# A common item sequence and its engines chosen anew, with fewer first blank products and 23 blanks at waits

## The chip, the cores and the metric

The program runs on all 8 cores of one Trainium2 chip, each on its own sequence of 256 tokens, with no exchange between cores. The metric is the device time of the slowest core in microseconds. A core has TensorE (PE, matrix products, with weight loads shown as PEld), VectorE (DVE), ScalarE (ACT), GpSimd (POOL) and SyncE (SP, which only issues transfers here).

## What is computed

Two layers, each a gated cross attention and a gated feed-forward part. Per core the tokens are x (256 x 128) and the memory is ctx (256 x 128); there are 16 heads of width 8.

```python
x = x + tanh(g_xattn[0]) * attention_L0(layernorm(x), ctx, ctx)      # causal, scale 1/sqrt(8)
x = x + tanh(g_ffn[0]) * ffn_L0(layernorm(x), weight, scale, bias)   # rows rounded to fp8, then one 128x128 product
x = x + tanh(g_xattn[1]) * attention_L1(layernorm(x), ctx, wq, wk, wv, wo, rel_bias)   # bias by distance, not causal
x = x + tanh(g_ffn[1]) * ffn_L1(layernorm(x), wg, w1, w3)            # 8 experts, the best 2 by gate, silu(h1) * h3
```

## The kernel before

The work is cut into 476 small items, and one list, TOKENS (line 45 on), names them in a common sequence. Each engine walks the list and takes the items whose home it is, in the list's order. A suffix such as `@dve` or `@pool` moves one item to another engine than HOME says, and `+n` puts n blank products (128 x 256, line 892) ahead of a PE item, after it has taken its PSUM bank. Every item waits on semaphores for just what it reads, so the list sets the order on each engine and nothing else. No engine but PE has more than its own queue: an item that waits holds up all that stand behind it on that engine.

The names: c is the block of 128 query tokens (0 or 1), layer is the first number after the name. `q0stat`, `x1s`, `x2s`, `x3s` are layer norm statistics, `pow` is the power -1/2 on POOL. `q0d`, `qhi`, `qrest`, `qmid`, `qlow` split a query block into bf16 pieces, `qdup` repeats one; `k0hi`, `k0rest`, `k0mid`, `k0low`, `k0dup` do so for the keys, and `k1...` for the layer 1 keys, which `k1p` makes. `kT` (line 908) and `qT` (918) turn keys and queries, `kc` and `qc` (809 on DVE, 401 on ACT) copy the turned ones out of PSUM. `F` (943, 945, 947) is the first score product, `M` (736, DVE) the row maxima, `T`/`B` turn and copy the maxima, `G` (967, 970) is the second score product, `E` (475, ACT) the exponential, `W` the causal cut in layer 0 (564, POOL) and the product with the bias table `ebias` in layer 1 (570 on POOL, 842 on DVE). `V` (989) multiplies by the values, `OC` copies, `OT` turns and `AT` divides. `x1` (859), `x2` (866), `x3` (872) and `y` (878) are the four sums with the residual. `xd` and `fp8` round rows to fp8 ahead of `qzT`, `qzc` and `ff`; `dec` unpacks the fp8 weight in 7 steps. `xsw` is the row's factor for x2. `aT`, `x3T`, `x3p`, `lg`, `h1`, `h3`, `th`, `si`, `ev`, `dg`, `acc` are the last projection, the gates and the experts of layer 1. `z0` and `z1` clear halves of the key tiles.

PSUM has eight banks in four families, taken in turn: S (2) for F, E (2) for G, C (3) for turns and small products, O (1) for V and acc. A PE item waits until the item that had its bank has been copied out.

The bias table is made on the chip: `rmax`, `tabT`, `tabtr`, `tab`, `distp`, `dist` give a vector per head by distance. SP writes it to memory (`distw`) and reads it back spread as `ebias` in four transfers (table0 to table3, of four heads each, 768 KB each). Item W of layer 1 with unit u waits for table u // 2. PE starts with WARM blank products of 512 columns (line 1110), which need nothing but the cleared tile `blank`.

Of the kernel before, what the change touches and what calls it, by code (L numbers as in the profile page):

```python
# [49 lines left out]
F.0.0.0 dist qc.0.0.1 v0.1 kc.0.1.0.0@dve qc.0.1.0@act z1.0 M.0.0.0 F.0.0.3 fc M.0.0.3 dec.0 kc.0.1.0.1 gates qT.0.1.1  # L50
qc.0.1.1@act F.0.0.1 M.0.0.1 T.0.0.0 B.0.0.0 dec.1 T.0.0.3 F.0.0.2 M.0.0.2 z1.1 G.0.0.0 T.0.0.1 k1hi B.0.0.3@dve
F.0.1.0 B.0.0.1 kT.0.1.1 F.0.1.2 M.0.1.0 E.0.0.0 k1rest.1@pool G.0.0.1 M.0.1.2 kc.0.1.1.0 T.0.0.2 B.0.0.2 dec.2
G.0.0.3 E.0.0.1 kc.0.1.1.1 dec.3 F.0.1.3 M.0.1.3 W.0.0.0 V.0.0.0 F.0.1.1 M.0.1.1 E.0.0.3 W.0.0.1 G.0.0.2 F.0.1.7
k1rest.0@pool E.0.0.2 dec.4 T.0.1.1 V.0.0.1 T.0.1.0 M.0.1.7 W.0.0.2 B.0.1.0@dve B.0.1.1@dve F.0.1.6 OC.0.0.0
k1mid.0@act M.0.1.6 dec.5 F.0.1.4 V.0.0.2 OT.0.0.0 AT.0.0.0.0 M.0.1.4 W.0.0.3 dec.6 V.0.0.3 G.0.1.3 OC.0.0.1 F.0.1.5
consts AT.0.0.0.1 G.0.1.2 E.0.1.3 M.0.1.5 OT.0.0.1 AT.0.0.1.0 AT.0.0.1.1 T.0.1.3 E.0.1.2 B.0.1.3 G.0.1.1 T.0.1.2 x1.0
k1low.0@pool E.0.1.1 W.0.1.3 W.0.1.2 G.0.1.0 x1s.0.0 B.0.1.2@dve x1s.0.1 E.0.1.0 kT.1.0.1 v1p kT.1.0.0 W.0.1.1 xd.0.0
x1s.0.2 G.0.1.4 W.0.1.0 kc.1.0.1.0 pow.1.0 kc.1.0.1.1 xd.0.1 E.0.1.4 xd.0.2 G.0.1.5 xd.0.3 fp8.0.0 fp8.0.1 fp8.0.2
fp8.0.3 V.0.1.0 v1c wqp V.0.1.1 fp8.0.4 kc.1.0.0.1@dve G.0.1.6 qzT.0 qzc.0@dve E.0.1.5 G.0.1.7 wqc@dve x1b.0@dve
kc.1.0.0.0 OC.0.1.0 ff.0 xsw.0 x2.0 x2s.0.0 W.0.1.5 x2s.0.1 x2s.0.2 W.0.1.4 V.0.1.2 OT.0.1.0 x2T.0 E.0.1.6 W.0.1.6  # L60
x2c.0@dve AT.0.1.0.0 E.0.1.7 W.0.1.7 k1mid.1@act pow.2.0 AT.0.1.0.1 V.0.1.3 OC.0.1.1 q1p.0 qhi.1.0@act qrest.1.0
OT.0.1.1 qdup.1.0 k1low.1@pool kT.1.1.0 qmid.1.0@act kT.1.1.1 kc.1.1.0.0 AT.0.1.1.0 AT.0.1.1.1 kc.1.1.0.1 x1.1
qlow.1.0@pool x1s.1.0 x1s.1.1 xd.1.0 xd.1.1 qT.1.0.0 kc.1.1.1.0 qc.1.0.0@act xd.1.2 xd.1.3 fp8.1.0 x1s.1.2@pool
pow.1.1 xsw.1 fp8.1.1 fp8.1.2 woT F.1.0.0 kc.1.1.1.1 F.1.0.1 qT.1.0.1 woTg qc.1.0.1@act M.1.0.0 fp8.1.3@pool
fp8.1.4@pool M.1.0.1 F.1.0.2 M.1.0.2 qzT.1 F.1.0.3 qzc.1 T.1.0.0 B.1.0.0 ff.1 M.1.0.3 F.1.0.5 G.1.0.1 E.1.0.1 x1b.1
x2.1 x2s.1.0 x2s.1.1 x2s.1.2 pow.2.1 x2T.1 M.1.0.5 G.1.0.0 F.1.0.6 x2c.1 q1p.1 E.1.0.0 qhi.1.1@act M.1.0.6 qrest.1.1
T.1.0.1 B.1.0.1 W.1.0.1 F.1.0.4 F.1.0.7 qdup.1.1 G.1.0.3 qmid.1.1@act E.1.0.3 G.1.0.2 M.1.0.4 T.1.0.2 B.1.0.2 qlow.1.1
qT.1.1.0 E.1.0.2 M.1.0.7 qT.1.1.1 qc.1.1.0 qc.1.1.1 G.1.0.5 E.1.0.5 T.1.0.3 F.1.1.2 G.1.0.4 W.1.0.0 B.1.0.3@dve
F.1.1.3 wogp G.1.0.7 M.1.1.2 M.1.1.3 F.1.1.4 E.1.0.4 W.1.0.3 G.1.0.6 W.1.0.2 E.1.0.7 T.1.1.1 M.1.1.4 F.1.1.5 E.1.0.6
M.1.1.5 W.1.0.6@dve V.1.0.0 F.1.1.1 T.1.1.2 M.1.1.1 F.1.1.0 wogc@dve B.1.1.1 G.1.1.3 W.1.0.5 V.1.0.1 G.1.1.2 wog  # L70
W.1.0.4 M.1.1.0 B.1.1.2 E.1.1.3 E.1.1.2 G.1.1.4 OC.1.0.0@dve F.1.1.6 T.1.1.0 B.1.1.0@dve E.1.1.4 F.1.1.7 M.1.1.7
M.1.1.6 V.1.0.2 G.1.1.1 E.1.1.1 G.1.1.0 W.1.0.7 V.1.0.3 W.1.1.3 OT.1.0.0 E.1.1.0 W.1.1.0@dve W.1.1.2 T.1.1.3
AT.1.0.0.0 OC.1.0.1 B.1.1.3 AT.1.0.0.1 G.1.1.5 E.1.1.5 OT.1.0.1 AT.1.0.1.0 W.1.1.1 AT.1.0.1.1 G.1.1.7 E.1.1.7 G.1.1.6
aT.0 aTc.0 V.1.1.0 W.1.1.5 W.1.1.7@dve x3T.0 x3p.0 x3.0 W.1.1.4 V.1.1.1 x3s.0.0 x3s.0.1 x3c.0 lg.0 E.1.1.6
x3s.0.2@pool OC.1.1.0 pow.3.0 rs3.0.0 lgs.0.0 rank.0.0 h1.0.0 W.1.1.6@dve rank.0.2 rs3.0.1 lgs.0.1 nmr.0 th.0.0
rank.0.1 rank.0.3 V.1.1.2 rs3.0.2 OT.1.1.0 V.1.1.3 h3.0.0 AT.1.1.0.0 si.0.0 ge.0 gk.0 dg.0.0 OC.1.1.1@dve gsum.0.0
h1.0.1 dg.0.1@pool AT.1.1.0.1 ev.0.0 OT.1.1.1 AT.1.1.1.0 th.0.1 AT.1.1.1.1 si.0.1 acc.0.0 aT.1 aTc.1 x3p.1 x3T.1
gsum.0.1 h3.0.1 gsum.0.2 x3.1 x3s.1.0 x3s.1.1 x3s.1.2 pow.3.1 rs3.1.0 x3c.1 lg.1 ev.0.1 lgs.1.0 rank.1.1 lgs.1.1
h1.1.1 rank.1.0 h1.1.0 nmr.1 acc.0.1 rank.1.2 th.1.1 rank.1.3 si.1.1 ge.1 gk.1 th.1.0 si.1.0 y.0 rs3.1.1 dg.1.0 h3.1.0
# [1112 lines left out]
```

## Time and profile before

| | us |
|---|---|
| median of 3 runs | 75.73 (75.58 to 76.15) |
| profiled execution, its own time | 75.57 |
| its span, slowest core (core 5) | 73.8 |
| spans of the eight cores | 71.4 to 73.8 |
| busy on core 5: PE, DVE, ACT, POOL | 62.6, 57.3, 48.2, 44.7 |

The time of an execution is a little more than the span of its slowest core, which runs from the first to the last instruction there. PE is called busy also where its products run at the lower of its two clocks. No engine is busy for the whole span, so the time is set by who waits for whom. The profile's granted clock is 1.00 at 2.4 GHz and 0.50 at 1.2 GHz; in the first microseconds it reads 1.00 although the products run at the lower one, so there the durations are to be read.

### The profile page before, as it was taken

How to read it: one execution, taken by the hardware profiler on the slowest of the kernel's cores; microseconds unless marked ns; L12 is line 12 of the kernel's file. 1: busy time of each engine (PE TensorE's matmuls, PEld its weight loads, DVE VectorE, ACT ScalarE, POOL GpSimd, SP SyncE). 2: the span in 40 equal slices, each digit the busy share in tenths (PEclk: the TensorE clock that was granted, in tenths of full speed). 3: DMA queues.
4: the chain of work that ended last, by engine and by line, in shares of the span. 5: the costliest groups of instructions: out<-in, count | busy, mean ns of one | idle time of the engine just before them, and what ended most of it. 6: DMA issues, size and time to landing. Idle time of an engine off the chain costs nothing.

```text
span 73.8 us, 1988 instructions; the slowest of 8 cores (71.4 to 73.8 us)
## 1 busy us (share of the span) xinstructions
PE 62.6 (85%) x628; PEld 39.5 (53%) x628; DVE 57.3 (78%) x173; ACT 48.2 (65%) x108; POOL 44.7 (60%) x88
## 2 busy tenths in 40 slices
...
DMA packets 6762, 5.30 MB, mean 72 GB/s; under 512 B 1072, under 2 KB 6704, under 8 KB 6752
## 3 DMA queue, kind: packets, MB, share of 16 engines
...
HBM read 5.01 MB, written 0.16 MB: 70 GB/s over the span
## 4 chain that ended last, share of the span: by engine, by line
PE 62%; DVE 22%; issue 7%; ACT 4%; POOL 1%; DVEq 0%; POOLq 0%
PE pO L989 8%; PE pO L1110 7%; PE pS L947 6%; PE pO L1103 5%; DVE qx L736 5%; PE pC L918 3%; PE pE L970 3%; PE pC L1094 3%; PE pS L1088 2%; PE pC L1088 2%; PE pE L1094 2%; PE pC L957 2%; PE pS L945 2%; PE pS L934 2%; PE pS L937 2%
## 5 line engine op out<-in xcount | busy, mean ns | idle before, releaser
L736 DVE TENSOR_REDUCE qx<-pS 128x2 bf16<-128x512 f32 (+1 forms) x28 | 18.8, 691 | 2.2 <-PE pS L943 1.0
L475 ACT ACTIVATE probs<-pE 128x512 f32<-128x512 f32 x24 | 14.1, 598 | 3.4 <-PE pE L970 3.0
L570 POOL TENSOR_TENSOR probs<-probs,ebias 128x512 f32<-128x512 f32 x12 | 14.9, 1271 | 0.9 <-ACT probs L475 0.9
L989 PE MATMUL pO<-probs,vals 128*9 128x128 f32 x224 | 9.1, 274 | 0.1
L564 POOL TENSOR_SCALAR_AFFINE_SELECT probs<-probs 128x256 f32<-128x256 f32 (+1 forms) x12 | 5.8, 488 | 5.0 <-ACT probs L475 4.9
L970 PE MATMUL pE<-qB,kS 128*128 128x128 bf16 x96 | 8.5, 219 | 0.0
L947 PE MATMUL pS<-kS,qA 128*128 128x256 bf16 x32 | 6.7, 302 | 1.0 <-ACT qA L401 0.5
L970 PEld LDWEIGHTS pE<-qB,kS 128*128 128x128 bf16 x96 | 6.0, 97 | 1.7 <-issue 0.8
L1110 PE MATMUL pO<-blank 128*128 128x512 bf16 x12 | 5.3, 632 | 1.4 <-POOL blank L484 1.4
L989 PEld LDWEIGHTS pO<-probs,vals 128*9 128x9 f32 x224 | 4.6, 89 | 3.1 <-issue 1.6
L401 ACT ACTIVATE kS<-pC 64x512 bf16<-64x512 bf16 x10 | 5.9, 590 | 0.3
L538 POOL TENSOR_TENSOR rs<-rs,minus_half 128x1 f32<-128x1 f32 x6 | 3.4, 566 | 4.1 <-DVE rs L652 3.8
L603 POOL TENSOR_SCALAR diag<-idf,gk 128x128 f32<-128x128 f32 x8 | 4.8, 614 | 1.6 <-DVE gk L777 1.6
L918 PE MATMUL pC<-idb,qx 128*128 128x128 bf16 x24 | 3.1, 274 | 2.3 <-POOL qx L558 1.4
L957 PE MATMUL pC<-idb,qx 128*128 128x128 bf16 x32 | 4.3, 219 | 0.5 <-DVE rd L745 0.4
L1103 PEld LDWEIGHTS pO<-ev,diag 128*128 128x128 f32 x32 | 3.9, 191 | 1.4 <-issue 1.4
L401 ACT ACTIVATE qB<-pC 128x256 bf16<-128x256 bf16 x10 | 3.8, 382 | 1.2 <-PE pC L957 1.2
L1103 PE MATMUL pO<-ev,diag 128*128 128x128 f32 x32 | 4.2, 279 | 0.1
L401 ACT ACTIVATE o<-pO 128x256 f32<-128x256 f32 x6 | 2.3, 383 | 2.9 <-PE pO L989 2.9
L947 PEld LDWEIGHTS pS<-kS,qA 128*128 128x128 bf16 x32 | 2.1, 100 | 3.3 <-issue 1.8
L1110 PEld LDWEIGHTS pO<-blank 128*128 128x128 bf16 x12 | 1.6, 144 | 4.2 <-issue 2.8
L918 PEld LDWEIGHTS pC<-idb,qx 128*128 128x128 bf16 x24 | 2.3, 124 | 2.7 <-issue 1.7
...
## 6 DMA issues: line engine op xcount, KB each, us to landing
...
```

What stands on the lines that cost most here:

```text
L401: nc.scalar.activation(dst, src, ACT.Copy, scale=scale).then_inc(sems[counter(kind, *at_)], 1)
L475: nc.scalar.activation(dst, bank("G", *at_)[:, :], ACT.Exp, scale=1.0 if layer else SCALE).then_inc(sems[counter(*item)], 1)
L564: signal(pool.affine_select(out=pu, in_=pu, compare_op=ALU.is_ge, fill=0.0, base=0, pattern=[[0, HG if c == 0 else 2], [1, P]], channel_mu ...
L570: signal(pool.tensor_tensor(probs[1, c][:, u], probs[1, c][:, u], bias_of(c, u), ALU.mult), *item)
L736: signal(v.tensor_reduce(dst, bank("F", layer, c, u)[:, :].rearrange("p (n k) -> p n k", n=len(hs)), AX.X, ALU.max, negate=True), "M", lay ...
L918: last = tr(dst[:, a * P:(a + 1) * P], stack_of(qx[layer], c * H + 8 * hf + 2 * a), idb[:, :])
L947: last = mm(dst[:, j * S:(j + 1) * S], q[:, u, :], k[:, h, :], start=True, stop=True)
L957: last = tr(dst[:, a * P:(a + 1) * P], stack_of(qx[layer], c * H + HG * g + 2 * a), idb[:, :])
L970: last = mm(dst[:, (2 * j + kb) * P:(2 * j + kb + 1) * P], k[:, h, tokens(kb)], q[:, u, :], start=True, stop=True)
L989: last = mm(psum["O", 0][32 * j:32 * j + DH + 1, g * P:(g + 1) * P], vals[layer][:, kb, HG * g + j, :], src, start=(kb == 0), stop=(kb == ...
L1103: last = mm(psum["O", 0][:, 0:D], diag[:, c, t, j, :], ev[:, c, t, j * D:(j + 1) * D], start=(t == 0 and j == 0), stop=(t == 1 and j == 3))
L1110: mm(psum["O", 0][:, :], blank[:, 0:P], blank[:, :], start=True, stop=True)
```

## The change

TOKENS is written anew: the same items in another common sequence, with other suffixes. WARM is 8, not 12. 23 blank products of 256 columns are put at five places: six ahead of kT.0.0.1, six ahead of qT.1.0.0, five ahead of F.1.0.0, two ahead of G.1.1.6 and four ahead of x3T.1. SP reads the table ahead of w1 and w3. The bodies of the items are untouched. The first rows of the list stand here for all of it:

```diff
-WARM = 12
+WARM = 8
-k0hi.0 q0stat.0.0 k0rest.0 q0stat.0.1 k0mid.0@dve k0low.0 q0stat.0.2@pool q0d.0 k0dup.0 kT.0.0.1 v0.0 q0stat.1.0 rmax
+q0stat.0.0 k0hi.0 q0stat.0.1 k0rest.0 q0stat.0.2 v0.0 q0d.0 q0stat.1.0 z0 k0mid.0 pow.0.0 qhi.0.0 q0stat.1.1 qrest.0.0
+qmid.0.0 k0dup.0 k0low.0@pool qlow.0.0 qdup.0.0 kT.0.0.1+6 kc.0.0.1.0 kT.0.0.0 qT.0.0.1 q0d.1 q0stat.1.2@pool k0hi.1
...
             load(dist_d, dist[:, :], "distw")
-            load(w1_s[:, :, :], w1.rearrange("e i o -> i e o"), "ldw1")
             sp.wait_ge(sems["distw"], TOTAL["distw"])
             for g in range(NG):
                 spread = bass.AP(dist_d.tensor, HG * g * 2 * S, [[1, P], [2 * S, HG], [1, W]])
                 load(ebias[:, HG * g:HG * (g + 1), :], spread, f"table{g}")
+            load(w1_s[:, :, :], w1.rearrange("e i o -> i e o"), "ldw1")
             load(w3_s[:, :, :], w3.rearrange("e i o -> i e o"), "ldw3")
```

**Place 1, DVE at the start.** DVE's queue after the clearing of the tiles, before the change (x_s is the input, ctxn the memory, kx0 and qx0 the split keys and queries of layer 0):

```order
L621 CAST kx0<-ctxn 128x16x8
L646 BN_STATS bn0<-x_s 128x6
L624 TENSOR_TENSOR rk0<-ctxn,kx0 128x128
L649 BN_AGGR mv0<-bn0 128x2
L809 CAST kx0<-rk0 128x32x8
L627 TENSOR_TENSOR kx0<-rk0,kx0 128x16x8
L836 TENSOR_SCALAR d0<-x_s,mv0 128x128
L646 BN_STATS bn0<-x_s 128x6
L832 TENSOR_REDUCE rmax<-relT 16x1
L649 BN_AGGR mv0<-bn0 128x2
L621 CAST kx0<-ctxn 128x16x8
L836 TENSOR_SCALAR d0<-x_s,mv0 128x128
```

And with it, from the same place:

```order
L646 BN_STATS bn0<-x_s 128x6
L621 CAST kx0<-ctxn 128x16x8
L649 BN_AGGR mv0<-bn0 128x2
L624 TENSOR_TENSOR rk0<-ctxn,kx0 128x128
L652 TENSOR_SCALAR rs0<-mv0 128x1
L836 TENSOR_SCALAR d0<-x_s,mv0 128x128
L646 BN_STATS bn0<-x_s 128x6
L667 TENSOR_SCALAR qx0<-d0,rs0 128x16x8
L649 BN_AGGR mv0<-bn0 128x2
L670 SCALAR_TENSOR_TENSOR rq0<-d0,rs0,qx0 128x128
L809 CAST qx0<-rq0 128x16x2x8
L674 TENSOR_TENSOR qx0<-rq0,qx0 128x16x8
```

The middle and low pieces of the first keys leave DVE, and all pieces of the first queries (qx0<-d0, rq0, qx0<-rq0) come to stand ahead of the first copy of turned keys.

**Place 2, ACT around dist.** ACT's queue before the change, in the part that leads to the first scores of layer 0 (kS0 are turned keys, vals0 the values, dist the distance vector):

```order
L401 ACTIVATE kS0<-pE1 64x4x128
L401 ACTIVATE kS0<-pE0 64x4x128
L401 ACTIVATE dist<-pC1 16x512
L401 ACTIVATE vals0<-ctxn 128x16x8
L401 ACTIVATE qA0<-pC0 128x512
```

And with it, behind the four exponentials of block 0 and two of block 1 in layer 0, from the copy of an attention output (o0) on:

```order
L401 ACTIVATE o0<-pO0 128x256
L401 ACTIVATE kx1<-rk1 128x32x8
L401 ACTIVATE tab<-pC0 32x16
L401 ACTIVATE qB0<-pC2 128x256
L475 ACTIVATE probs01<-pE0 128x512
L475 ACTIVATE probs01<-pE1 128x512
L401 ACTIVATE dist<-pC0 16x512
L401 ACTIVATE woTg<-pC2,tg 128x128
```

The vector dist moves from ahead of layer 0's first scores to behind the exponentials probs01 of units 2 and 3; tab, just ahead, moves with it.

**Place 3, DVE between x1.0 and x2.0.** DVE's queue from x1.0 on, before the change (bn and mv are statistics, d1 and amax the fp8 rounding):

```order
L859 SCALAR_TENSOR_TENSOR x1<-at0,tg,x_s 128x128
L646 BN_STATS bn1<-x1 128x6
L809 COPY qB0<-pC0 128x256
L649 BN_AGGR mv1<-bn1 128x2
L706 TENSOR_SCALAR d1<-x1,mv1 128x128
L652 TENSOR_SCALAR rs1<-mv1 128x1
L708 TENSOR_REDUCE amax<-d1 128x1
L710 TENSOR_SCALAR floor<-amax 128x1
L712 RECIPROCAL inv<-floor 128x1
L715 TENSOR_SCALAR yq<-d1,inv 128x128
L717 TENSOR_SCALAR mg<-yq 128x128
L719 TENSOR_SCALAR mg<-mg 128x128
```

And with it, from the reciprocal of the rounding scale on (mag, fold and code are the decode steps):

```order
L712 RECIPROCAL inv<-floor 128x1
L689 TENSOR_SCALAR code<-code 128x128
L715 TENSOR_SCALAR yq<-d1,inv 128x128
L691 TENSOR_SCALAR mag<-code 128x128
L717 TENSOR_SCALAR mg<-yq 128x128
L693 TENSOR_SCALAR fold<-mag 128x128
L719 TENSOR_SCALAR mg<-mg 128x128
L695 TENSOR_TENSOR mag<-mag,fold 128x128
L721 TENSOR_TENSOR yq<-yq,mg 128x128
L697 TENSOR_TENSOR mag<-mag,sign 128x128
L723 TENSOR_TENSOR qz<-yq,mg 128x128
L809 COPY o0<-pO0 128x256
```

Five of the seven decode steps now stand between the steps of the rounding of block 0, which depend on each other; before, all seven stood ahead of x1.0.

## Rows read from the trace of the kernel before

**Rows 1.** First line of the page, slowest core.
```profile
span 73.8 us, 1988 instructions; the slowest of 8 cores (71.4 to 73.8 us)
```

**Rows 2.** Spans and granted clock of two other cores.
```profile
core 1: 73.3 us, clock 0.977
core 2: 71.4 us, clock 0.976
```

**Rows 3.** Timeline, core 5: start, duration (us), engine, line, operation, tiles, idle before.
```profile
1.40 5.30 PE L1110 MATMUL pO<-blank 128*128 128x512 bf16 x12 [1.40 <-POOL blank L484]
6.49 0.87 PE L908 MATMUL pE<-idb,kx 128*128 128x128 bf16 x8
...
7.40 0.43 DVE L809 COPY kS<-pE 64x512 bf16<-64x512 bf16 x1 [1.62 <-PE pE L908]
...
8.70 0.43 POOL L558 TENSOR_TENSOR qx<-rq,qx 128x128 bf16<-128x128 f32 x1 [1.87 <-DVE qx L809]
...
12.65 0.70 DVE L736 TENSOR_REDUCE qx<-pS 128x4 bf16<-128x512 f32 x1 [0.86 <-PE pS L943]
```

**Rows 4.** Timeline, core 2: first key turn, first maxima.
```profile
5.41 0.61 PE L908 MATMUL pE<-idb,kx 128*128 128x128 bf16 x8
...
10.65 1.30 DVE L736 TENSOR_REDUCE qx<-pS 128x4 bf16<-128x512 f32 x2 [0.40 <-PE pS L943]
```

**Rows 5.** Page, costliest groups: times executed | busy us, mean ns | idle before, releaser.
```profile
L736 DVE TENSOR_REDUCE qx<-pS 128x2 bf16<-128x512 f32 (+1 forms) x28 | 18.8, 691 | 2.2 <-PE pS L943 1.0
L475 ACT ACTIVATE probs<-pE 128x512 f32<-128x512 f32 x24 | 14.1, 598 | 3.4 <-PE pE L970 3.0
```

**Rows 6.** Timeline, core 5: x1.0, x2.0, F.1.0.0, aT.0 and y.1.
```profile
24.64 0.35 DVE L859 SCALAR_TENSOR_TENSOR x<-at,tg,x_s 128x128 f32<-128x128 f32 x1 [0.54 <-DVE at L748]
...
29.72 0.35 DVE L866 SCALAR_TENSOR_TENSOR x<-pC,xsw,x1b 128x128 f32<-128x128 f32 x1
...
35.50 1.01 PE L947 MATMUL pS<-kS,qA 128*128 128x256 bf16 x4 [0.52 <-ACT qA L401]
...
54.20 0.30 PE L1062 MATMUL pC<-idf,at 128*128 128x128 f32 x1 [0.18 <-DVE at L748]
...
71.50 0.35 DVE L878 SCALAR_TENSOR_TENSOR y<-pO,sc,x 128x128 f32<-128x128 f32 x1 [1.19 <-PE pO L1103]
```

**Rows 7.** Windows: busy us (count) by engine, PEclk, DMA share, GB/s; cores 4, 5.
```profile
33.50:39.90 6.40, 6.14 (x35) 3.99 (x36) 5.62 (x14) 3.93 (x11) 3.00 (x5) 0.50 0.02 6
...
10.30:13.60 3.30, 2.85 (x22) 2.32 (x23) 1.62 (x7) 2.70 (x6) 2.11 (x5) 0.52 0.15 29
...
34.40:37.60 3.20, 2.68 (x17) 1.52 (x15) 2.76 (x10) 2.33 (x5) 1.95 (x5) 0.50 0.01 2
```

**Rows 8.** Starts on core 4 (F.1, aT) and core 1 (key turn, x1).
```profile
L947 PE MATMUL pS<-kS,qA x32: 269/283/422, 33.7 to 48.6; 128*128 128x256 bf16 x32
...
L1062 PE MATMUL pC<-idf,at x2: 273/286/300, 52.5 to 60.5; 128*128 128x128 f32 x2
...
6.50 0.61 PE L908 MATMUL pE<-idb,kx 128*128 128x128 bf16 x8
...
L859 DVE SCALAR_TENSOR_TENSOR x<-at,tg,x_s x2: 350/473/596, 23.4 to 32.5; 128x128 f32<-128x128 f32 x2
```

**Rows 9.** Page, costliest groups: the powers on POOL.
```profile
L538 POOL TENSOR_TENSOR rs<-rs,minus_half 128x1 f32<-128x1 f32 x6 | 3.4, 566 | 4.1 <-DVE rs L652 3.8
```

**Rows 10.** Groups of lines kept apart by shape, DVE: key copies.
```profile
L809 DVE COPY kS<-pC 64x512 bf16<-64x512 bf16 x2 | 0.8, 422 | 0.7 <-PE pC L908 0.7
```

**Rows 11.** Timeline and window, core 5: dist, and the stretch of tables and weights.
```profile
10.85 0.59 ACT L401 ACTIVATE dist<-pC 16x512 f32<-16x512 f32 x1
...
13.10:33.50 20.40, 17.81 (x241) 12.29 (x239) 17.72 (x56) 16.11 (x36) 10.02 (x22) 0.98 0.99 205
```

**Rows 12.** Timeline, core 5, POOL: scaled products begin.
```profile
40.40 8.67 POOL L570 TENSOR_TENSOR probs<-probs,ebias 128x512 f32<-128x512 f32 x7
```

More of the change, by code:

```diff
@@ L50 @@
[L50 to L79, printed above, removed]
@@ L80 @@
-ev.1.0 h3.1.1 rs3.1.2 gsum.1.0 ev.1.1 dg.1.1@pool acc.1.0 gsum.1.1 gsum.1.2 acc.1.1 y.1
+q0stat.0.0 k0hi.0 q0stat.0.1 k0rest.0 q0stat.0.2 v0.0 q0d.0 q0stat.1.0 z0 k0mid.0 pow.0.0 qhi.0.0 q0stat.1.1 qrest.0.0
+qmid.0.0 k0dup.0 k0low.0@pool qlow.0.0 qdup.0.0 kT.0.0.1+6 kc.0.0.1.0 kT.0.0.0 qT.0.0.1 q0d.1 q0stat.1.2@pool k0hi.1
+v0.1@dve k0rest.1 kc.0.0.1.1@dve kc.0.0.0.1@dve pow.0.1 qhi.0.1 qc.0.0.1@act qT.0.0.0 k1p k0mid.1 qc.0.0.0
+k0low.1@pool qrest.0.1 fv kc.0.0.0.0 F.0.0.2 M.0.0.2 F.0.0.3 M.0.0.3 k0dup.1 qmid.0.1@act qlow.0.1@pool k1c rmax
```

34 lines of the change are left out of this document (31 added, 3 removed).

## The prediction, made before the changed kernel was run

> **What bounds the kernel now.** I read the spans of the eight cores first, then the timeline of the slowest core and of the fastest, then the starts of single lines on the other cores, and last the windows with the granted clock. The profiled execution took 75.57 us for a slowest span of 73.8 us (core 5), so 1.77 us lie outside the span; 75.57 is 0.16 below the median of 75.73 [rows 1]. The cores end up to 2.4 us apart on equal work [rows 2]. That spread is made at the start. The blank products of core 5 cost 0.424 us for 512 columns (1.2 GHz) to their end, so the first key turn starts at 6.49; on core 2 it starts at 5.41 [rows 3, 4]. The 1.1 us between them is nearly still there at the first maxima pass.
>
> After the key turn DVE is the engine that all wait for, by its order. Its queue stands 1.62 us at the copy of keys (7.40, kc.0.0.0.1), and the splitting of the queries lies behind that copy: POOL's last query piece comes at 8.70. The keys' second half waits too, and the first row maxima M start at 12.65 [rows 3]. From there to x1.0 (24.64) DVE is nearly full: 12 M of 0.69 us are 8.3 of 12.0 us [rows 3, 5, 6].
>
> From x1.0 to x2.0 (29.72) a serial DVE chain runs, 5.08 us, then 5.78 us through norm, query projection and splitting to F.1.0.0 at 35.50 [rows 6]. From there M and the scaled products fill DVE and POOL; aT.0 is at 54.20, 18.7 us on. The tail, 17.3 us to y.1 at 71.50, is mostly PE's f32 products.
>
> Does the clock set that middle part? Core 4 ran 6.4 us at granted 0.50 (1.2 GHz), core 5 only 3.2 us [rows 7]. Core 4 took 33.7 to 52.5 from F.1.0.0 to aT.0, that is 18.8 us, against 18.7 [rows 6, 8]. Twice the time at the low clock cost 0.1 us: there PE has slack. The early stretch is different. Core 5 had 3.3 us at clock 0.52 from 10.3 on, core 1 none there, and both made the first key turn at 6.5. Core 1 has x1.0 at 23.4, core 5 at 24.6: 1.2 us for a low clock in layer 0 [rows 7, 8].
>
> **Part 1, the start.** Eight blanks of 512 columns and six of 256 are eleven units of 0.424 us at the low clock, not twelve: end at 1.40 + 4.66 = 6.1 on a core like core 5, earlier on one like core 2. Are the keys ready by then? The low piece of k0 is now POOL's, behind the first power of 0.57 us [rows 9]. Keys' rest 4.0, ACT's middle 4.5 to 4.9 behind z0, POOL 5.0 to 5.5: ready at 5.5. So the blanks may still end last, by 0.6 us, but nothing rests on that now: the queries run on DVE meanwhile. Statistics 3.2 to 4.1, power to 5.0, qhi, qrest, qmid, qlow at about 0.3 us each: 6.25, against 9.1 before. DVE then does four short pieces for token block 1 (to 7.1), two key copies of 0.42 (7.95), qhi.0.1, a query copy and qrest.0.1 (0.2 + 0.41 + 0.35): M starts at 9.0. PE is no later: two key turns, two query turns and the 0.7 us of k1p end at about 7.9, F.0.0.2 at 8.4. Gain 12.65 - 9.0 = 3.65 us on core 5, 10.65 - 9.0 = 1.65 on core 2; since the start is no longer PE's, the cores should also draw together.
>
> The Trainium skill has a rule that speaks against fewer blanks: the page "TensorE: Matmul & The Clock Gate", in its part on the clock gate, says that warming is a matter of time under load and not of a number of products, so that real work fills in at the low clock what blanks don't. By it the 16 turns after the blanks would take about 0.107 us each where 0.055 is possible, 0.8 us. The sum above has them at the low clock on such a core already and comes out at DVE's 9.0.
>
> **Part 2, M to x1.0.** Before, this was 12.0 us. DVE now keeps two of seven decode steps ahead of x1.0 (five leave, 1.3 us) and one B copy fewer (0.28). It takes on three key and query copies of 0.42 [rows 10], one OC copy of 0.41 and rmax of 0.16. Net +0.1: 12.1 us, x1.0 at 21.1.
>
> **Part 3, x1.0 to x2.0.** Five decode steps and k1low.1 (0.22 to 0.35 each) are put between dependent steps; half of each fills a gap in the chain, so qz ends 4.2 us after x1.0 where it was 3.5. Then DVE has OC.0.1.0, xsw and two key copies (0.41 + 0.2 + 0.84) in its way before x2.0: 5.6 us, against 5.08. ff needs 0.9 us through PE and ACT in that time and is hidden, if ACT is free. x2.0 at 26.7.
>
> **Part 4, x2.0 to F.1.0.0.** Norm and power are done 2.0 us after x2.0, ACT's qhi at 2.4. DVE has k1low.0, four AT pieces and x1.1 by then, and takes qrest, x1s.1.0, qmid, x1s.1.1, qlow: 3.65. The six blanks ahead of qT.1.0.0 fit before that at the high clock (0.65) and cost 0.4 at the low one. Turn 0.3, copy 0.6, and the key turn with five blanks ahead of F make it 5.0 us, against 5.78. F.1.0.0 at 31.7.
>
> **Part 5, layer 1.** POOL's scaled products fall from 12 to 11, DVE's rise from 4 to 5. DVE's queue to its last M gets one more product (0.6) and loses wogc and a query copy: +0.4 us. In the tail POOL's diagonals move to ACT, which must then do eight of 0.32 us in a row, 2.5 us; they end before acc.1.0 does. The last POOL product waits behind pow.3.0, but its V was already as late before. PE's products are the same; four blanks stand where it waits for ACT's atT anyway. I take -0.2 for x3p ahead of x3T. So 36.0 + 0.2 us from F.1.0.0 to y.1.
>
> **Part 6, the tables.** dist leaves ACT at about 22 in place of 11.4 [rows 11], since tabT, tab and dist stand behind layer 0's exponentials. Before, tables and both weights (4.2 MB) moved in 20.4 us at 205 GB/s [rows 11]. The tables alone, 3.1 MB, need 15.3 us, 3.8 each: 27.4, 31.2, 35.0, 38.8, with the write of dist before them. POOL's first product came 4.9 us after F.1.0.0 [rows 6, 12], so now at 36.6; the first that wants table 2 is third (39.1), the first with table 3 fifth (41.6). Spare: 4.1 and 2.8 us. w1 and w3 land by 44, needed after 50. Cost nothing; the cover is POOL's own queue.
>
> **Sum.** 9.0 + 12.1 + 5.6 + 5.0 + 36.2 = 67.9 for y.1; the end follows 2.3 us later as before: 70.2. A walk that follows one engine at a time misses waits between them; I add 0.3. Span 70.5, time 72.3 us.
>
> **Rivals.**
> A, ACT becomes the bound in layer 0. From OC.0.0.0 (about 19.9) to the end of qzc.0 ACT has 6 exponentials of 0.60 [rows 5] and ten copies of 0.17 to 0.6, 7.3 us in all: 27.2, where I have 25.6. Against it: ACT overlaps the end of one with the start of the next, some 0.1 us each. It gives x2.0 at 27.6 and 73.2.
> B, the low clock catches layer 0 on some core, as on core 5: +1.2 us, 73.5. For it: PE still waits at 6 to 9 us. Against: core 1 escaped it with blanks as long, and six more blanks now stand ahead of the key turn.
> C, the blanks hold the high clock through layer 1 and it does pay: at most half of 3.2 us, 70.7. Cores 4 and 5 speak against.
> D, the other side: the tables come late. Then the third and fifth product on POOL wait, and V, aT and the tail with them. It decides against the change when table 2 lands after 42.5 (39.1 plus the 3.4 gained), which needs dist at 29.5, not 22. Landing at 44 gives 72.3 + 4.9 = 77.2. For it: the whole path of dist is behind x1.0 now; against: 2.8 us of cover and a steady rate.
> E, DVE's new order only moves the wait and layer 1 gives the gain back (+3 us): 75.4, no change. Nothing in its queue counts shows 3 us.
>
> **Chances.** Forecast 0.48, A 0.20, B 0.14, C 0.08, E 0.06, D 0.04. A measurement of this kernel can tell about 1%, 0.76 us. Faster takes the forecast, A, B and C (0.90), less 0.02 for A and B together: 0.88; within 1% 0.07; slower 0.05. The range holds forecast, A, B and C: 70.7 to 74.0.
>
> **What would show it.** Right: first M at 9.0 on every core; cores within about 1 us of each other; x1.0 at 21.1, x2.0 26.7, F.1.0.0 31.7; about 36 us from there to y.1; no wait of POOL on a table. Wrong: M at 10 or later (ACT's z0 or the loads hold the start), qzc.0 long after qzT.0 (A), a clock of 0.5 before 20 us (B), a POOL product waiting for a DMA (D).

## The result, and the profile after

The changed kernel takes 71.15 us (median of 4 runs, 70.14 to 71.74) against 75.72 us (75.58 to 76.15) for the kernel before on the same chip: a ratio of 0.930, with a 95% interval of 0.920 to 0.941. The ratio compares only the faster runs of each kernel (70.14 and 70.88 of the changed one), and the profiled execution below, 71.42 us, is one of the slower ones. The change is faster, as forecast, but by more: the ratio times 75.72 is 70.4 us, 1.9 us under the forecast of 72.3 and under the lower end of the range, 70.7.

The head of the page of after, slowest core (core 1), with the rows that answer to [rows 1, 5, 9]:

```profile
span 69.6 us, 2021 instructions; the slowest of 8 cores (68.0 to 69.6 us)
...
PEclk9999999999999999999999999999999999999999
...
PE 60%; DVE 22%; issue 8%; ACT 4%; POOL 2%; DVEq 0%; ACTq 0%
...
L736 DVE TENSOR_REDUCE qx<-pS 128x2 bf16<-128x512 f32 (+1 forms) x28 | 18.7, 689 | 1.0 <-PE pS L947 0.4
L475 ACT ACTIVATE probs<-pE 128x512 f32<-128x512 f32 x23 | 13.0, 594 | 3.6 <-PE pE L970 3.2
...
L538 POOL TENSOR_TENSOR rs<-rs,minus_half 128x1 f32<-128x1 f32 x6 | 3.5, 583 | 0.8 <-DVE rs L652 0.5
```

The mean costs of these operations are those of before within 3% (689 ns against 691, 594 against 598, 583 against 566). The granted clock is 0.9 or more in every slice, and the cores end 1.6 us apart in place of 2.4. Of the 71.42 us, 1.82 lie outside the span.

The same points on core 0, in its timeline (start, duration, engine, line, operation, tiles, idle before):

```profile
9.60 0.69 DVE L736 TENSOR_REDUCE qx<-pS 128x4 bf16<-128x512 f32 x1
...
20.81 0.36 DVE L859 SCALAR_TENSOR_TENSOR x<-at,tg,x_s 128x128 f32<-128x128 f32 x1 [0.20 <-DVE at L748]
...
26.94 0.35 DVE L866 SCALAR_TENSOR_TENSOR x<-pC,xsw,x1b 128x128 f32<-128x128 f32 x1 [0.56 <-PE pC L1045]
...
31.99 0.38 PE L947 MATMUL pS<-kS,qA 128*128 128x256 bf16 x2
...
36.99 1.26 POOL L570 TENSOR_TENSOR probs<-probs,ebias 128x512 f32<-128x512 f32 x1
...
48.69 0.33 PE L1062 MATMUL pC<-idf,at 128*128 128x128 f32 x1
...
65.62 0.35 DVE L878 SCALAR_TENSOR_TENSOR y<-pO,sc,x 128x128 f32<-128x128 f32 x1 [1.42 <-PE pO L1103]
```

| point | before, core 5 | predicted | after, core 0 |
|---|---|---|---|
| first M | 12.65 | 9.0 | 9.60 |
| x1.0 | 24.64 | 21.1 | 20.81 |
| x2.0 | 29.72 | 26.7 | 26.94 |
| F.1.0.0 | 35.50 | 31.7 | 31.99 |
| aT.0 | 54.20 | (not given) | 48.69 |
| y.1 | 71.50 | 67.9 | 65.62 |

Up to F.1.0.0 the forecast is 0.3 us off. Behind it, it is 2.6 us too long on this core: 36.2 us foretold to y.1, 33.6 measured. Of that, F.1.0.0 to aT.0 fell from 18.70 to 16.70 us. I had put +0.4 on the way to DVE's last M. The second set of runs below has the same 16.6 to 16.7 us on cores 1, 2, 5 and 7, where PE does not stand.

Two windows show that way (columns as in [rows 7]). From F.1.0.0 to the end of the last M, core 5 before:

```profile
35.50:51.84 16.34, 14.67 (x177) 9.46 (x181) 15.11 (x32) 11.43 (x26) 12.99 (x13) 0.93 0.01 2
```

and core 0 after:

```profile
32.00:47.07 15.07, 13.49 (x183) 9.11 (x181) 14.33 (x34) 12.15 (x28) 10.33 (x12) 1.00 0.84 188
```

DVE does two instructions more in 0.78 us less busy time, and idles 0.74 us in place of 1.23. From the last M to aT.0 another 0.74 us went (2.36 to 1.62); this part is the same against every core of before (2.36 or 2.37 on all eight). One instruction stands out in the two timelines. Before, core 5, the low piece of the second query block (qlow.1.1, line 674, both inputs in SBUF) and POOL:

```profile
40.40 3.76 POOL L570 TENSOR_TENSOR probs<-probs,ebias 128x512 f32<-128x512 f32 x3
...
41.81 1.22 DVE L674 TENSOR_TENSOR qx<-rq,qx 128x128 bf16<-128x128 f32 x1
...
43.18 0.65 PE L918 MATMUL pC<-idb,qx 128*128 128x128 bf16 x8 [0.92 <-DVE qx L674]
...
52.61 0.69 DVE L842 TENSOR_TENSOR probs<-pE,ebias 128x512 f32<-128x512 f32 x1 [0.78 <-ACT pE L475]
```

After, core 0:

```profile
38.69 0.28 DVE L674 TENSOR_TENSOR qx<-rq,qx 128x128 bf16<-128x128 f32 x1
...
39.25 1.27 POOL L570 TENSOR_TENSOR probs<-probs,ebias 128x512 f32<-128x512 f32 x1 [1.00 <-ACT probs L475]
...
46.98 0.68 DVE L842 TENSOR_TENSOR probs<-pE,ebias 128x512 f32<-128x512 f32 x1
```

The last row of each is DVE's last product ahead of aT.0, which waited 0.78 us for ACT before and now follows at once. As for line 674, the same instruction took 1.22 us while POOL ran its scaled products back to back, and 0.28 us in POOL's gap. The gap exists because the product W.1.0.1 is now DVE's; the run with it back on POOL, below, has no gap.

But core 5 is the exception among the cores of before. Core 0 there:

```profile
33.16:49.83 16.67, 15.83 (x177) 10.41 (x181) 14.97 (x33) 11.37 (x26) 12.97 (x13) 0.82 0.01 3
...
40.47 0.56 DVE L674 TENSOR_TENSOR qx<-rq,qx 128x128 bf16<-128x128 f32 x1
```

Six of the eight cores took 0.56 to 0.67 us at line 674, and their layer 1 was no shorter: F.1.0.0 to aT.0 is 18.8 to 19.0 us there, against 18.7 on core 5. They lose the time elsewhere: on core 0 DVE idles 1.70 us, at a granted clock of 0.82 where core 5 has 0.93. So the 1.22 us are not by themselves what made the old layer 1 long.

A second thing was not foreseen. All cores are within 0.2 us of each other until 48.3 us. Then core 1's timeline shows PE standing in front of 16 products, with nothing that releases it; core 0 does them at once:

```profile
49.79 0.62 PE L989 MATMUL pO<-probs,vals 128*9 128x128 f32 x16 [1.67 <-issue]
```

```profile
48.14 0.62 PE L989 MATMUL pO<-probs,vals 128*9 128x128 f32 x16
```

Core 6 stands 1.4 us there, core 3 0.8, core 4 0.6, and cores 0, 2, 5 and 7 less than 0.5. In the windows of 1 us (columns as above) the standing cores are those whose weights are still arriving: from 46 to 47 us the DMA share is 0.12 to 0.35 on the four, and at most 0.06 on the others. Core 1:

```profile
46.00:47.00 1.00, 1.00 (x22) 0.47 (x20) 1.00 (x3) 1.00 (x4) 0.74 (x2) 1.00 0.31 78
47.00:48.00 1.00, 1.00 (x14) 0.76 (x12) 0.97 (x4) 0.87 (x2) 1.00 (x2) 1.00 0.09 21
```

Core 0 has a DMA share of 0.00 in both. This gives two theories to test: **L** (layer 1): DVE's share of the order, and in it the collision of qlow.1.1 with POOL (the two running at once, and DVE waiting), is where the extra gain came from. **S** (stand): PE's own instructions are fetched late when the late w1 and w3 still move. The rivals: the full clock of layer 1 is the gain (C of the prediction), or the blanks are.

### The profile page after: what moved, and what is told of

Read it like the earlier page. It is cut to its first block, busy times and chain, and to the rows that moved or that the text cites. A ratio compares the mean times of both kernels' runs of the same rounds, so it can differ in the third digit from the quotient of the medians.

```text
span 69.6 us, 2021 instructions; the slowest of 8 cores (68.0 to 69.6 us)
## 1 busy us (share of the span) xinstructions
PE 59.8 (86%) x647; PEld 39.4 (57%) x647; DVE 56.3 (81%) x174; ACT 48.6 (70%) x116; POOL 38.2 (55%) x79
## 4 chain that ended last, share of the span: by engine, by line
PE 60%; DVE 22%; issue 8%; ACT 4%; POOL 2%; DVEq 0%; ACTq 0%
PE pO L989 9%; PE pE L970 6%; PE pO L1103 5%; PE pS L947 5%; DVE qx L736 3%; PE pC L1088 3%; PE pS L1088 3%; PE pS L945 3%; PE pE L1094 2%; PE pC L1094 2%; ACT kS L401 2%; PE pC L957 2%; PE pC L998 2%; PE pS L937 2%; PE pC L918 2%
## 5 line engine op out<-in xcount | busy, mean ns | idle before, releaser
L736 DVE TENSOR_REDUCE qx<-pS 128x2 bf16<-128x512 f32 (+1 forms) x28 | 18.7, 689 | 1.0 <-PE pS L947 0.4
L475 ACT ACTIVATE probs<-pE 128x512 f32<-128x512 f32 x23 | 13.0, 594 | 3.6 <-PE pE L970 3.2
L570 POOL TENSOR_TENSOR probs<-probs,ebias 128x512 f32<-128x512 f32 x11 | 13.7, 1274 | 1.8 <-ACT probs L475 1.8
L989 PE MATMUL pO<-probs,vals 128*9 128x128 f32 x224 | 8.9, 274 | 1.7 <-issue 1.7
L989 PEld LDWEIGHTS pO<-probs,vals 128*9 128x9 f32 x224 | 4.7, 89 | 4.6 <-issue 3.8
L947 PE MATMUL pS<-kS,qA 128*128 128x256 bf16 x32 | 5.9, 271 | 0.4 <-DVE qx L736 0.2
L401 ACT ACTIVATE diag<-idf,gk 128x128 f32<-128x128 f32 x16 | 4.9, 388 | 1.2 <-DVE gk L777 1.2
L1110 PE MATMUL pO<-blank 128*128 128x512 bf16 x8 | 3.6, 631 | 1.4 <-POOL blank L484 1.4
L401 ACT ACTIVATE kS<-pC 64x512 bf16<-64x512 bf16 x8 | 4.6, 585 | 0.1
L543 POOL TENSOR_SCALAR rs<-mv 128x1 f32<-128x1 f32 x4 | 1.0, 244 | 6.2 <-DVE mv L649 6.2
L957 PE MATMUL pC<-idb,qx 128*128 128x128 bf16 x32 | 4.3, 219 | 0.0
L842 DVE TENSOR_TENSOR probs<-pE,ebias 128x512 f32<-128x512 f32 x5 | 3.3, 685 | 0.0
L998 PE MATMUL pC<-idf,o 128*128 128x128 f32 x16 | 3.3, 287 | 0.0
```

What stands on the lines that cost most here:

```text
L401: nc.scalar.activation(dst, src, ACT.Copy, scale=scale).then_inc(sems[counter(kind, *at_)], 1)
L475: nc.scalar.activation(dst, bank("G", *at_)[:, :], ACT.Exp, scale=1.0 if layer else SCALE).then_inc(sems[counter(*item)], 1)
L570: signal(pool.tensor_tensor(probs[1, c][:, u], probs[1, c][:, u], bias_of(c, u), ALU.mult), *item)
L736: signal(v.tensor_reduce(dst, bank("F", layer, c, u)[:, :].rearrange("p (n k) -> p n k", n=len(hs)), AX.X, ALU.max, negate=True), "M", lay ...
L947: last = mm(dst[:, j * S:(j + 1) * S], q[:, u, :], k[:, h, :], start=True, stop=True)
L957: last = tr(dst[:, a * P:(a + 1) * P], stack_of(qx[layer], c * H + HG * g + 2 * a), idb[:, :])
```

## Experiments

**The changed kernel again.**

> The changed kernel once more, as the yardstick of this chip. The theory of late instruction loads (PE stands after 47 us with nothing to wait for, on some cores, because its next instructions are fetched while w1 and w3 still move) expects spans of 67.5 to 70 us that differ between cores by such a stand and by nothing else, and a time of 70 to 71.7 us. If the spread came from the clock or from the tables, the cores would differ ahead of 47 us already.

Measured: 70.87 us (70.56 to 71.41), ratio 0.942 (0.934 to 0.949). First M at 9.04 on most cores and at 9.61 on cores 0 and 3. Cores 4, 6 and 0 stand 1.4, 1.1 and 0.6 us at L989; cores 1 and 3, which stood 1.7 and 0.8 before, do not stand 0.5 us. DMA share of 46 to 47 us: 0.10, 0.08 and 0.09 on these three, at most 0.01 on the rest. So the stand moves with the traffic, not with the core. The two first M are told apart by one pair of rows. Core 0, 9.61:

```profile
8.13 0.85 DVE L667 TENSOR_SCALAR qx<-d,rs 128x128 bf16<-128x128 f32 x1
8.17 0.43 POOL L553 TENSOR_TENSOR kx<-rk,kx 128x128 bf16<-128x128 f32 x1 [1.46 <-ACT kx L401]
```

Core 4, where POOL comes 0.3 us later, 9.04:

```profile
8.12 0.29 DVE L667 TENSOR_SCALAR qx<-d,rs 128x128 bf16<-128x128 f32 x1
...
8.47 0.42 POOL L553 TENSOR_TENSOR kx<-rk,kx 128x128 bf16<-128x128 f32 x1 [1.76 <-ACT kx L401]
```

**Without the 23 blanks** (the eight at the start stay).

```diff
-kT.0.0.1+6
+kT.0.0.1
...
-qT.1.0.0+6
+qT.1.0.0
...
-F.1.0.0+5
+F.1.0.0
...
-G.1.1.6+2
+G.1.1.6
...
-x3T.1+4
+x3T.1
```

> The changed kernel without its 23 blanks at waits (the 8 first ones stay). My theory (DVE sets layer 1, PE has slack there, the clock is nearly free): the clock falls to 0.5 for some us between 25 and 45 on most cores, and the time stays within 0.5 us of the changed kernel's, first maxima at 9.6 as before. The rival (the blanks hold the clock, and the clock is what layer 1 gained): from F.1.0.0 to aT.0 18.3 us or more in place of 16.7, time 1.5 to 2.2 us longer. If the clock falls in layer 0 as well, that adds up to 1.2 us under both.

Measured: 70.56 us (70.31 to 70.93), ratio 0.937 (0.929 to 0.946), no slower than the changed kernel run beside it (70.87). The low clock is back:

```profile
core 0: 68.0 us, clock 0.975
...
core 3: 69.0 us, clock 0.945
```

F.1.0.0 to aT.0 takes 16.7 us on four cores, as with the full clock, 17.0 to 17.3 on three, and 17.4 us on core 3, which has more of the low one. So the blanks do hold the clock. It is worth up to 0.8 us on single cores, and cannot be the 2.0 us that layer 1 lost on cores like 0. What it is worth in the kernel's time is not shown: taking the blanks out lost those 0.8 us on core 3, the slowest, and took away the stands of PE, up to 1.7 us, in the same edit. No run takes the blanks out of a kernel that has no stands. No core stands 0.5 us at L989 here, though traffic runs into the window of 46 to 47 us on five of them (share up to 0.20). S needs more than late traffic.

The first M comes at 9.5 to 9.6 on all cores, on five of them with qhi.0.1 at 0.28 to 0.29 us. There PE is what DVE waits for, as on core 3:

```profile
9.63 1.47 DVE L736 TENSOR_REDUCE qx<-pS 128x4 bf16<-128x512 f32 x2 [0.51 <-PE pS L943]
```

Its turns run at the low clock (1.01 us for eight where 0.61 is possible). So eight blanks alone are too few at the start on such cores; the six ahead of kT.0.0.1 are part of what makes 9.04 possible.

**Weights early**: w1 and w3 loaded right behind wg, ahead of the wait for dist.

```diff
+            load(w1_s[:, :, :], w1.rearrange("e i o -> i e o"), "ldw1")
+            load(w3_s[:, :, :], w3.rearrange("e i o -> i e o"), "ldw3")
...
-            load(w1_s[:, :, :], w1.rearrange("e i o -> i e o"), "ldw1")
-            load(w3_s[:, :, :], w3.rearrange("e i o -> i e o"), "ldw3")
```

> The changed kernel, but w1 and w3 are read right after wg, ahead of the wait for dist. Late instruction loads: transfers end near 41 us, the stand of PE at V.1.1.0 is gone on all cores, the cores agree within 0.3 us and the time is 70.0 us or a little less, 0.5 to 1.5 us under the changed kernel's median. Rival (the stand has another cause, say PE's queue at the 32-wide products): the spread of spans stays at 1 to 2 us and the time does not move.

Measured: 69.74 us (69.71 to 69.81, 6 runs), ratio 0.926 (0.921 to 0.932). No core stands at L989, aT.0 comes at 48.0 to 48.7 on all eight, and the runs spread over 0.1 us where the changed kernel's spread over 0.9. What S expected came true, and this beats both kernels: 1.1 us under the changed kernel run beside it. No kernel with early weights below has a stand over 0.2 us either. The spans still fall into two groups, 67.4 and 68.0, by the first M (9.04 or 9.60), with core 7 between them (9.30).

**The blanks alone, in the kernel before**: 8 in place of 12 at the start, and the 23 at the same items.

```diff
-WARM = 12
+WARM = 8
...
-F.1.0.0
+F.1.0.0+5
```

> The kernel before with only the blanks of the change: 8 first ones and the 23 at the same five items; order and transfers as before. My theory: the start gains what the shorter first run of blanks gives (0 to 0.4 us, first maxima 12.3 to 12.6 on the slowest core), the cores still end 1 us or more apart unless the early low clock is gone, and layer 1 still needs 18.5 to 18.9 us from F.1.0.0 to aT.0: time 74.3 to 75.6 us. Rival (clock): layer 1 shortens to about 17 us and the time falls below 74.

Measured: 77.69 us (76.70 to 78.88), ratio 1.022 (1.007 to 1.036): slower, where 74.3 to 75.6 was expected. F.1.0.0 to aT.0 stays at 18.2 to 18.7 us, so the clock theory fell here too. By the timelines, what cost the time is mostly PE standing without a releaser during the tables' traffic or just behind it; the tail from aT.0 to y.1 is 0.4 to 0.6 us longer as well. Core 0:

```profile
23.77 0.27 PE L970 MATMUL pE<-qB,kS 128*128 128x128 bf16 x2 [1.52 <-issue]
...
33.71 0.22 PE L908 MATMUL pC<-idb,kx 128*128 128x128 bf16 x1 [2.02 <-issue]
```

All eight cores stand at a key turn like the last one, 0.6 to 2.0 us, at 31.7 to 33.8. In the profiled execution of before none stands in that stretch; core 1 alone stands, 1.7 us at an earlier key turn, at 24.81. My expectation counted what blanks take on PE and had no such stand in it.

**qlow.1.1 late** (an edit of the early-weights kernel, 69.74, like the next one; they ran on another chip, where its near twin with twelve first blanks took 69.76): behind M.1.0.7 on DVE, where POOL is busy.

```diff
-qhi.1.1@act qrest.1.1 F.1.0.5 G.1.0.2 M.1.0.5 qdup.1.1 qmid.1.1@act qlow.1.1 F.1.0.7 G.1.0.3 V.1.0.0 M.1.0.7 T.1.0.2
+qhi.1.1@act qrest.1.1 F.1.0.5 G.1.0.2 M.1.0.5 qdup.1.1 qmid.1.1@act F.1.0.7 G.1.0.3 V.1.0.0 M.1.0.7 qlow.1.1 T.1.0.2
```

> The kernel with early weights, and qlow.1.1 one row maxima pass later on DVE (behind M.1.0.7), where it meets POOL's second bias product (39.24 to 40.51). Theory of the shared way to SBUF (a DVE product of two SBUF tiles stands until POOL's running product is done): qlow.1.1 takes 1.1 to 1.3 us in place of 0.28, everything behind it on DVE is 0.9 us later, the time is 0.5 to 1.0 us above early weights alone (69.74). Rival (in the kernel before it took 1.22 us for its own reasons, its tiles or its form): 0.28 us again, and at most 0.3 us in the time.

Measured: 71.11 us (71.09 to 71.21), ratio 0.940 (0.936 to 0.945). Core 0:

```profile
38.67 1.26 POOL L570 TENSOR_TENSOR probs<-probs,ebias 128x512 f32<-128x512 f32 x1 [0.99 <-ACT probs L475]
38.71 1.38 DVE L674 TENSOR_TENSOR qx<-rq,qx 128x128 bf16<-128x128 f32 x1
...
40.23 0.61 PE L918 MATMUL pC<-idb,qx 128*128 128x128 bf16 x8 [1.45 <-DVE qx L674]
...
40.65 0.42 DVE L809 COPY qA<-pC 128x512 bf16<-128x512 bf16 x1 [0.37 <-PE pC L918]
```

The instruction waits out the whole product of POOL (1.26 us) and PE waits behind it; F.1.0.0 to aT.0 takes 18.0 us in place of 16.6. The mechanism held, its price was 1.4 us where I had 0.5 to 1.0. Of that, 1.10 us are the wait itself (1.38 less 0.28). The edit also puts the instruction 0.6 us later, and DVE then waits 0.37 us for PE's turn; how much of the other 0.3 us is the place alone, no run separates.

**W.1.0.1 back on POOL.**

```diff
-B.1.0.0 G.1.0.0 E.1.0.0 F.1.0.6 M.1.0.6 x2T.1 x2c.1 G.1.0.1 E.1.0.1 W.1.0.1@dve T.1.0.1 B.1.0.1 W.1.0.0 q1p.1
+B.1.0.0 G.1.0.0 E.1.0.0 F.1.0.6 M.1.0.6 x2T.1 x2c.1 G.1.0.1 E.1.0.1 W.1.0.1 T.1.0.1 B.1.0.1 W.1.0.0 q1p.1
```

> The kernel with early weights, and W.1.0.1 on POOL as in the kernel before, not on DVE. Shared way: POOL is busy from 36.9 to 39.4, qlow.1.1 (at about 38.0) takes 0.9 to 1.4 us in place of 0.28; DVE has shed 0.6 us of product, so its queue is 0 to 0.6 us later, and POOL, with a twelfth product, 0.3 to 1.3 us. Time 0 to 1 us above 69.74. Rival (it is the number of products on POOL that set layer 1): qlow.1.1 stays 0.28, and the time rises by a whole product, 1.25 us.

Measured: 72.01 us (71.10 to 72.35), ratio 0.944 (0.937 to 0.952). Early weights alone have 0.926, so the ratios put it some 1.4 us above them, more than expected. Core 0:

```profile
36.70 3.77 POOL L570 TENSOR_TENSOR probs<-probs,ebias 128x512 f32<-128x512 f32 x3 [0.23 <-ACT probs L475]
...
37.98 1.35 DVE L674 TENSOR_TENSOR qx<-rq,qx 128x128 bf16<-128x128 f32 x1
...
39.44 0.62 PE L989 MATMUL pO<-probs,vals 128*9 128x128 f32 x16 [1.52 <-POOL probs L570]
```

F.1.0.0 to aT.0 is 18.0 us on seven cores; on core 6 it is 19.1 with a stretch at the low clock. DVE has one product of 0.69 us less to do here and layer 1 is 1.4 us longer: Part 5's way of counting, reversed by one edit. But this run does not price the collision. qlow.1.1 is slow again and done at 39.33, and PE comes to its turn only at 40.12: it stands 1.52 us in front of V.1.0.0 for POOL's second product, which the extra one has pushed back. The 1.4 us come by POOL's queue, nearer to the rival's 1.25, although the rival's sign, 0.28 us, did not appear.

**W.1.0.1 to DVE in the kernel before**, that part alone.

```diff
-T.1.0.1 B.1.0.1 W.1.0.1 F.1.0.4 F.1.0.7 qdup.1.1 G.1.0.3 qmid.1.1@act E.1.0.3 G.1.0.2 M.1.0.4 T.1.0.2 B.1.0.2 qlow.1.1
+T.1.0.1 B.1.0.1 W.1.0.1@dve F.1.0.4 F.1.0.7 qdup.1.1 G.1.0.3 qmid.1.1@act E.1.0.3 G.1.0.2 M.1.0.4 T.1.0.2 B.1.0.2 qlow.1.1
```

> The kernel before with one bias product moved: W.1.0.1 from POOL to DVE, as the change has it, and nothing else. Theory (the two-input addition qlow.1.1 on DVE stands still while POOL reads its own products, and the move opens a gap on POOL): qlow.1.1 takes about 0.3 us in place of 0.56 to 1.22, the turn of the queries behind it follows at once, and layer 1 from F.1.0.0 to aT.0 shortens from 18.7 to 19.0 us to 17.8 to 18.6; time 0.2 to 0.9 us below the kernel before. Rival (qlow.1.1 is hidden in the order of before, and DVE's extra product of 0.69 us is what counts, as my prediction had it): the stretch does not shorten or grows by up to 0.4 us, time the same or up to 0.5 us above.

Measured: 76.06 us (75.18 to 76.46, 12 runs), ratio 1.012 (1.007 to 1.018). Core 5:

```profile
39.83 1.27 POOL L570 TENSOR_TENSOR probs<-probs,ebias 128x512 f32<-128x512 f32 x1 [0.44 <-ACT probs L475]
...
41.24 0.62 PE L970 MATMUL pE<-qB,kS 128*128 128x128 bf16 x8 [0.64 <-DVE probs L842]
...
41.70 0.28 DVE L674 TENSOR_TENSOR qx<-rq,qx 128x128 bf16<-128x128 f32 x1
...
42.42 6.19 POOL L570 TENSOR_TENSOR probs<-probs,ebias 128x512 f32<-128x512 f32 x5 [1.32 <-ACT probs L475]
```

The collision is gone (0.28 us), and F.1.0.0 to aT.0 is still 18.5 to 19.5 us, where before it was 18.7 to 19.0. The rival won: in the old order PE now waits for DVE's product (0.64), and POOL idles 1.32 us behind the exponential that PE feeds. So freedom from the collision is needed for the short layer 1 in the new order, as qlow.1.1 late showed, and brings nothing by itself in the old one. The four cores with a late F.1.0.0 (33.7 to 34.9 at first M of 10.8 to 12.0) stand 1.6 to 2.2 us at L918 with no releaser.

**w1 ahead of the tables** in the changed kernel; w3 stays behind them.

```diff
+            load(w1_s[:, :, :], w1.rearrange("e i o -> i e o"), "ldw1")
             sp.wait_ge(sems["distw"], TOTAL["distw"])
...
-            load(w1_s[:, :, :], w1.rearrange("e i o -> i e o"), "ldw1")
```

> The changed kernel with w1 loaded ahead of the four bias tables, as before the change; w3 stays behind them. w1 is 0.5 MB, 2.6 us at 205 GB/s, so each table lands 2.6 us later. My Part 6 (spare of 2.8 us for table 3, 4.1 for table 2): the products wait for nothing or at most 0.2 us, first product on POOL at 37.0 as before, time within 0.3 us of the changed kernel (71.15, 70.87), and the stands of PE at L989 stay as they were, since the last transfer ends at the same time. Rival D in small (the spare is smaller than I had it): a bias product on POOL or DVE waits for a table, 0.5 to 2.5 us, and the time rises by as much.

Measured: 70.17 us (70.16 to 70.66), ratio 0.936 (0.926 to 0.945). Of my own expectation only the start of POOL's first product held (37.0): a table is waited for, the stands are gone, and the time is 0.7 us under the changed kernel's 70.87, not within 0.3. The rival had the waits, and not the longer time. w1 now moves while the write of dist is under way, the traffic is over by 46.0 us on every core, and no core stands at L989. Five cores wait for a table, 0.3 to 0.9 us. The tile of the tables (waits of its users), core 0:

```profile
  DMA ebias<-bias_by_distance: 0.6, 1
...
DMA to landing us min/median/max: 8.2/13.3/18.3
```

and in the changed kernel, core 1, where nobody waits:

```profile
L367 SPq DMA_DIRECT2D ebias<-bias_by_distance x4: 382/505/1602, 24.6 to 26.1; - x4
...
DMA to landing us min/median/max: 8.0/13.6/17.3
```

The last table of the changed kernel thus lands at up to 26.1 + 17.3 = 43.4 us. Its first user on POOL starts at 41.08 + 2 x 1.26 = 43.6. The cover is 0.2 us on this core, not the 2.8 of Part 6.

**The tables first, in the kernel before**, the change's order of loads alone: w1 behind the tables, ahead of w3.

```diff
-            load(w1_s[:, :, :], w1.rearrange("e i o -> i e o"), "ldw1")
...
+            load(w1_s[:, :, :], w1.rearrange("e i o -> i e o"), "ldw1")
             load(w3_s[:, :, :], w3.rearrange("e i o -> i e o"), "ldw3")
```

> The kernel before with the four bias tables loaded ahead of w1, the change's order of loads alone. There the tables start at about 13 us and are first read at 38 to 40 us, so nothing can wait for them in either order. Theory: time the same as before within 0.3 us (75.4 to 76.0). Rival (PE's stands come from what the transfers collide with, and the order matters to that): a difference of more than 0.5 us either way, with new idle time of PE that has no releaser.

Measured: 76.03 us (73.90 to 77.31) against 75.77, inconclusive: the runs spread over 3.4 us. No product waits for a table. In the profiled execution (73.90) two cores stand 1.6 and 2.2 us at L918 in front of F.1.0.0, and the others 0.9 us or less.

**Two edits at the start**, of the early-weights kernel: twelve blanks of 512 columns and none ahead of kT.0.0.1; and the query copy qc.0.0.0 ahead of qhi.0.1 on DVE, so that qhi.0.1 comes later against POOL's piece.

```diff
-WARM = 8
+WARM = 12
...
-kT.0.0.1+6
+kT.0.0.1
```

> The kernel with early weights, with 12 first blanks of 512 columns as before and none ahead of kT.0.0.1. My theory (the start belongs to DVE, the blanks' end matters only beyond it): on cores at the low clock the first key turn moves from 6.07 to 6.49, the key copies and with them the first maxima by 0 to 0.4 us, elsewhere nothing; time 0 to 0.4 us above 69.74. Rival (the four long blanks cost what they last): 0.9 us or more.

```diff
-v0.1@dve k0rest.1 kc.0.0.1.1@dve kc.0.0.0.1@dve pow.0.1 qhi.0.1 qc.0.0.1@act qT.0.0.0 k1p k0mid.1 qc.0.0.0
+v0.1@dve k0rest.1 kc.0.0.1.1@dve kc.0.0.0.1@dve pow.0.1 qc.0.0.1@act qT.0.0.0 k1p k0mid.1 qc.0.0.0 qhi.0.1
```

> The kernel with early weights, with the copy qc.0.0.0 ahead of qhi.0.1 on DVE. Shared way: qhi.0.1 took 0.85 us on cores where it met POOL's k0low.1 (first maxima 9.60) and 0.29 where it came just before (9.04). Behind the copy it starts at 8.5 and ends by 8.9 at the latest, so first maxima at 9.0 to 9.4 on every core, time 0.1 to 0.5 us below 69.74. Rival (the two groups of cores differ in how they start, by transfers or clock): first maxima stay at 9.04 and 9.60, no difference in time.

Measured: 69.76 us (69.71 to 69.80) with twelve blanks, ratio 0.922 (0.918 to 0.926). The key turn is up to 0.4 us later (6.50), the first M as before (9.04 to 9.61): twelve long blanks are worth no more than eight long and six short ones, and with either DVE sets the start. With the copy first 69.59 us (69.43 to 69.74), ratio 0.920 (0.916 to 0.923), the fastest median of all by 0.15 us, about the smallest gain I had expected; the intervals of the ratios overlap. The first M is at 9.28 on six cores, with qhi.0.1 at 0.51 us, and at 9.5 on cores 0 and 2, where it meets POOL more fully:

```profile
8.42 0.43 POOL L553 TENSOR_TENSOR kx<-rk,kx 128x128 bf16<-128x128 f32 x1 [1.70 <-ACT kx L401]
8.46 0.76 DVE L667 TENSOR_SCALAR qx<-d,rs 128x128 bf16<-128x128 f32 x1
```

## Why the prediction was too high

**Bounds.** "PE has slack" in the middle part at the low clock held on four cores: without blanks the clock falls there and the stretch stays at 16.7 us, but the other four lost 0.3 to 0.8 us. The comparison it rested on was not clean: core 5, with half of core 4's low clock, stood 0.66 us longer at line 674 (1.22 against 0.56), and the two can offset each other. That DVE's order sets the start held, as long as the blanks are no fewer.

**Part 1, the start: 9.0.** Measured 9.04 or 9.60. The sum is right where qhi.0.1 takes 0.29 us. Where it meets POOL's k0low.1 it takes 0.85, and I had priced it at 0.2 without looking at what runs beside it. That eight long blanks and six short ones do no harm held (twelve long ones: the same time); without the six, the first M was at 9.5 or later everywhere.

**Parts 2, 3, 4: 12.1, 5.6, 5.0.** Measured 11.2, 6.1, 5.1. The first was 0.9 too long, the second 0.5 too short; they nearly cancel, which is luck. Of the 0.9, 0.4 are core 5's own: the other seven cores of before took 11.6 us from the first M to x1.0, and only core 5 took 12.0. In Part 3 I had ff hidden, and x2.0 waited 0.56 us for it (L1045).

**Part 5, layer 1: 36.2.** This is the step that failed: "+0.4 us" for DVE's queue, from a count of its instructions, and the stretch else as before. Measured 33.6 us on core 0. Of the 2.6 us of error, 2.0 are an actual shortening of F.1.0.0 to aT.0 (0.78 of DVE's busy time, 0.49 of its idle time, 0.74 behind the last M), 0.4 are the surcharge, and the rest is in the tail. I carried 15.11 us of DVE time over as if each instruction had a fixed price, and the waits between the engines with it. Two things are shown by edits of the new order. Putting qlow.1.1 back beside POOL's product costs 1.4 us, 1.10 of them its own wait. Putting W.1.0.1 back on POOL costs 1.4 us too, by PE's wait of 1.52 us for POOL: the product that I had entered as +0.6 on DVE is a gain here, because it takes POOL out of PE's way. The two can't be added up, and neither explains the old order: with W.1.0.1 moved there, which also freed qlow.1.1, nothing was gained, and six cores had only 0.56 to 0.67 us at line 674 to begin with. What else shortens the stretch is the rest of the order. Its clearest piece is the 0.74 us behind the last M, where DVE's last product no longer waits 0.78 us for ACT; that I read from the timelines, and no run isolates it. How the 2.0 us divide stays open.

**Part 6, the tables: cost nothing.** True on all cores, but with 0.2 us to spare on one, since the tables land up to 4.6 us later than the 38.8 I worked out at 205 GB/s, and are wanted 2.0 us later than I had. The half-megabyte of w1 in front of them was enough to use the cover up. And "w1 and w3 land by 44, needed after 50" was the wrong question. They land as late as 47.3, early enough for their users, and their traffic goes with a stand of PE of 0.6 to 1.7 us on four cores.

**Sum.** The term for layer 1 made the forecast too high by 2.6 us on core 0. The stand of PE gave 1.65 of it back on core 1: y.1 at 67.27 there, against 67.9 foretold. The 0.3 us that I added at the end for waits between engines was not needed either. Without the stand the kernel takes 69.74.

**Rivals.** A (ACT the bound): x2.0 at 26.94, not 27.6; it fell. B (low clock in layer 0): no core has it; it fell. C: its condition came true on all cores; without the blanks four cores lose 0.3 to 0.8 us of layer 1, which is less than the 1.6 it had at most, and what that makes of the kernel's time is open. D (late tables): no wait. With w1 in front its mechanism appears, at 0.3 to 0.9 us. E (layer 1 gives the gain back): the reverse happened.
